# Adding eight gated experts of a token block: one VectorE reduction in place of four GpSimd additions

**Profiler page.** One profiled execution on the slowest core, in us unless ns is written; L12 is line 12 of the kernel. 1 busy time (PEld: TensorE's weight loads), 2 busy tenths in 40 slices (PEclk: granted clock), 3 DMA queues, 4 the chain that ended last, 5 costly groups with the idle time before them and its releaser, 6 DMA issues.

```text
span 4842.1 us, 91861 instructions
## 1 busy us (share of the span) xinstructions
PE 4476.9 (92%) x33764; PEld 1441.2 (30%) x33764; DVE 3143.6 (65%) x7464; ACT 3926.8 (81%) x4129; POOL 1826.1 (38%) x2056
## 2 busy tenths in 40 slices
PE   3899999999999999999999999999999999999994
PEld 1133323333223333223333223333222333232322
DVE  6366666766666766666766666766666766666544
ACT  0888888888888888888888888888888888888980
POOL 2124444333444333444333444333434323434333
PEclk8999999999999999999999999999999999999995
DMA  1110111110111110111110111110111110010100
GB/s 55 45 38 21 40 40 37 45 44 19 41 40 36 45 44 19 40 40 37 45 45 19 40 44 33 45 45 26 33 45 31 45 45 27 32 45 27 40 14 9
DMA packets 82288, 176.48 MB, mean 36 GB/s; under 512 B 6160, under 2 KB 7640, under 8 KB 81824
## 3 DMA queue, kind: packets, MB, share of 16 engines
q1 hardware_dynamic: 81824, 170.29, 11.2%
HBM read 86.31 MB, written 83.89 MB: 35 GB/s over the span
## 4 chain that ended last, share of the span: by engine, by line
PE 61%; POOL 15%; ACT 10%; DVE 6%; issue 6%; DMA 0%; SPq 0%; ACTq 0%; DVEq 0%; POOLq 0%
PE sums_acc L446 25%; ACT probs L578 10%; PE scores L426 9%; PE bank L472 8%; PE bank L519 6%; PE bank L535 4%; POOL hidden L627 4%; PE bank L484 3%; POOL normed_of L644 3%; POOL tokens_of L646 2%; POOL hidden L628 2%; POOL scratch L636 2%; PE bank L528 1%; POOL x L630 1%; PE bank L524 1%
## 5 line engine op out<-in xcount | busy, mean ns | idle before, releaser
L578 ACT ACTIVATE probs<-scores 128x1024 f32<-128x1024 f32 x4096 | 3921.2, 1034 | 782.9 <-PE scores L426 726.6
L446 PE MATMUL sums_acc<-probs,values 128*32 128x512 f32 x16384 | 2198.0, 609 | 0.2
L426 PE MATMUL scores<-queries,keys 32*128 32x512 f16 x8192 | 813.0, 387 | 79.2 <-ACT probs L578 27.2
L602 POOL TENSOR_TENSOR variance<-token_stats,eps 128x4 f32<-128x4 f32 x256 | 52.2, 204 | 1707.7 <-DVE token_stats L805 1707.7
L1018 DVE TENSOR_TENSOR hidden<-bank,gates_unscaled 128x512 f32<-128x512 f32 x512 | 353.4, 690 | 452.4 <-PE bank L535 394.2
L627 POOL TENSOR_TENSOR hidden<-hidden 128x512 f32<-128x512 f32 x256 | 376.8, 1472 | 305.0 <-DVE hidden L1018 300.6
L535 PE MATMUL bank<-w_expert,normed 128*128 128x512 f16 x1536 | 435.6, 394 | 52.9 <-DVE hidden L1018 47.9
L446 PEld LDWEIGHTS sums_acc<-probs,values 128*32 128x32 f32 x16384 | 323.3, 108 | 458.1 <-issue 443.5
L472 PE MATMUL bank<-padded,w_conv 128*128 128x512 f16 x1728 | 439.3, 389 | 20.1 <-DVE padded L796 12.9
L426 PEld LDWEIGHTS scores<-queries,keys 32*128 32x128 f16 x8192 | 206.1, 91 | 745.9 <-ACT probs L578 381.6
L519 PEld LDWEIGHTS bank<-w_project,hidden 128*128 128x128 f32 x2048 | 248.2, 195 | 158.7 <-issue 104.0
(11 more groups left out here) (164 smaller groups left out, 4463.6 us busy)
## 6 DMA issues: line engine op xcount, KB each, us to landing
key_rows<-turned SPq DMA_DIRECT2D x128, 256.0 KB
query_rows<-turned SPq DMA_DIRECT2D x128, 256.0 KB
keys<-key_rows SPq DMA_DIRECT2D x128, 256.0 KB
queries<-query_rows SPq DMA_DIRECT2D x128, 256.0 KB
image<-in_x SPq DMA_DIRECT2D x32, 512.0 KB, 3.3
out_image<-image_out SPq DMA_DIRECT2D x32, 512.0 KB, 3.0
sums<-in_conv_w SPq DMA_DIRECT2D x1, 576.0 KB
probs<-in_expert_w SPq DMA_DIRECT2D x1, 512.0 KB
```

What stands on the lines that cost most here:

```text
L426: last = nc.tensor.matmul(scores[pair % 3][:, head % 2 * HALF:(head % 2 + 1) * HALF], keys[rows, quad, 128 * blk:128 * (blk + 1)], queries ...
L446: last = nc.tensor.matmul(sums_acc[STRIP * head:STRIP * (head + 1), :], values[:, blk, 8 * (quad // 2) + 2 * head + quad % 2, :], probs[:, ...
L578: nc.scalar.activation(probs[:, at % RING, :], scores[at % 3][:, :], ACT.Exp, scale=SCORE_SCALE).then_inc(probs_ready, 1)
```

**Timings so far.**

| what | value |
|---|---|
| time, median of 3 runs | 4854.78 us (4854.27 to 4854.98) |
| the profiled execution: its own time | 4843.94 us |
| its span | 4842.1 us |
| granted TensorE clock, mean | 0.975 |
| TensorE matmul busy | 4476.9 us, 92% |
| ScalarE busy | 3926.8 us, 81% |
| VectorE busy | 3143.6 us, 65% |
| GpSimd busy | 1826.1 us, 38% |

**Task.**

```python
t = t + _L1_ffn_ref(_ln_t(t), router_w, router_b, expert_w, expert_b)
# _L1_ffn_ref:
router_probs = softmax(x @ router_w + router_b)
top_p, top_i = top_k(router_probs, 2)
top_p = top_p / sum(top_p)
expert_out = einsum('bnd,edc->bnec', x, expert_w) + expert_b
gathered = take_along_axis(expert_out, top_i[..., None], axis=2)
return einsum('bnk,bnkc->bnc', top_p, gathered)
```

**Modification.** The function `mix` goes from the GpSimd program to the VectorE program. It reduces the eight experts of a block with one `tensor_reduce` whose innermost axis runs over the eight experts, into a new tile `mixture`, and adds that to the block in `mixed` with a second instruction. It is issued right after VectorE has taken the second half of the block. VectorE's wait on `mixed_ready` goes; TensorE's stays.

```diff
+        mixture = sb("mixture", [128, C])
...
-            def mix(base, where, blk):
-                pool.wait_ge(job_taken, base + (where["expert", blk, 1] + 1))
-                pair = gated[:, blk % 2, :, :]
-                link(nc.gpsimd.tensor_tensor(pair[:, 0, :], pair[:, 0, :], pair[:, 1, :], ALU.add))
-                link(nc.gpsimd.tensor_tensor(pair[:, 0, 0:256], pair[:, 0, 0:256], pair[:, 0, 256:512], ALU.add))
-                link(nc.gpsimd.tensor_tensor(pair[:, 0, 0:128], pair[:, 0, 0:128], pair[:, 0, 128:256], ALU.add))
-                nc.gpsimd.tensor_tensor(mixed[:, blk, :], mixed[:, blk, :], pair[:, 0, 0:128],
-                                        ALU.add).then_inc(mixed_ready, 1)
...
-    (the eight calls of mix in the GpSimd step program)
...
+            def mix(blk):
+                link(nc.vector.tensor_reduce(mixture[:], gated[:, blk % 2, :, :]
+                                             .rearrange("p j (e c) -> p c (j e)", e=EXPERTS // 2), axis=AX.X, op=ALU.add))
+                nc.vector.tensor_tensor(mixed[:, blk, :], mixed[:, blk, :], mixture[:], ALU.add).then_inc(mixed_ready, 1)
...
-                elif kind == "expert" and j == 0:
-                    before_that(mixed_ready, BLOCKS * at + (i - 1))
...
                         gates_unscaled[:, i, 4 * j:4 * j + 4].unsqueeze(2).broadcast_to([128, 4, C]), ALU.mult))
+                    if j == 1:
+                        dve.wait_ge(job_taken, base + (number + 1))
+                        mix(i)
```

More of the change, by code:

```diff
@@ L654, in step_program @@
                 finish_phase, conv_phase = (phase + OFFSET["finish"]) % UNROLL, (phase + OFFSET["conv"]) % UNROLL
-                if "tail" in stages:
-                    mix(base, where, 7)
                 if "finish" in stages:
@@ L675, in step_program @@
                     make_angle(conv, conv_phase, 1)
[L676 to L679, removed]
                 if "conv" in stages:
@@ L682, in step_program @@
                     bias_residuals(conv, conv_phase, 1)
-                if "finish" in stages:
-                    mix(base, where, 3)
                 if "attend" in stages:
                     layer_rstd(1, step, 0)
-                if "finish" in stages:
-                    mix(base, where, 4)
                 if "attend" in stages:
                     scale_x1(step, 0)
-                if "finish" in stages:
-                    mix(base, where, 5)
-                    mix(base, where, 6)
                 pool.sem_clear(pool_step)
```

**Effect.** The edit cost 3.7% of the run time.

The changed kernel took 5030.92 us (5027.79 to 5036.67, four runs), against 4854.88 us before: a ratio of 1.0368, 95% interval 1.0355 to 1.038. It is slower by 176 us, and the time lies above the range that was given.

What follows compares the result with a forecast made beforehand. TensorE was taken to bound nearly all of an image's about 150 us; 4.6 us added less 3.3 us removed gave 1.3 us an image, 40 us slower, so 4895 us, between 4825 and 4975.

Steps and rivals of the forecast that it cites:

- What goes: TensorE's waits for GpSimd, 2.2 us an image at the image transpose and 1.07 us by the seventh expert half, vanish: 102 us.
- The price of a block: On VectorE, reduction up to 2.0 us, addition 0.3 and two self-waits 0.1: 1.6 to 2.4 us a block, 1.9 in the middle.
- the sign of dear steps: An operation stepping through its inputs took 0.39 us for only 128 elements, so the reduction was allowed up to 2.0 us.
- What reaches TensorE of the first three blocks: Among the first seven expert halves, three blocks add 5.7 us to VectorE, of which about 3 reach TensorE.
- some 3 us of idle time: VectorE's free time among the first seven expert halves, beside the normalisation and the image's splitting.
- The rest hides: VectorE's work for blocks after the sixth hides behind TensorE's 2.07 us period, adding nothing.
- The sum: Per image, 4.6 us added and 3.3 us removed: 1.3 us an image, 40 us slower.
- The way to the other side: Reduction only 1.2 us, VectorE's two-input operations shorter: some 2 us added, 3.3 removed, 4815 us; faster by over 0.2%: chance 0.25.

**Why the prediction was wrong.**

The direction was right, the size was not: 40 us slower was forecast, at most 120, and 176 was measured. The step that failed is how much of the new work on VectorE reaches TensorE: 4.6 us an image was forecast, and 9.7 us was measured. The main cause is the reduction's length: it reads each channel's eight experts 512 bytes apart and takes 1965 ns, on an engine that has almost no free time where the first blocks stand and which TensorE must wait for. With the same reduction over the same 1024 numbers in memory order (it then sums eight neighbours and not the eight experts of a channel), and nothing else changed, it took 1220 ns and the kernel 4844.7 us, the time of before within the interval. So the 745 ns of each of eight reductions, 6.0 us an image, carry 186 us, the whole loss and 10 us more.

**What goes: right in kind, a little too small.** I said that TensorE's waits for GpSimd, 2.2 us an image ahead of the image transpose and 1.07 us in the expert groups, would go, 102 us in all. They went. With only the short addition left on VectorE, and the sum over the other seven experts left out, the kernel took 4725.6 us, 127 us less than before, or 4.1 us an image. What I left out is the clock: in 11 of 26 steps of the kernel before, TensorE's granted clock fell behind the long wait for GpSimd, and groups 56 to 58 together took some 1.5 us longer, 0.65 us an image in the mean. That went with the wait. One reading of the trace was off: the 1.91 us for which VectorE waits for GpSimd stand before the fifth expert half, the first half of the third block, and not before the seventh.

**The price of a block: inside the bound, too low in the middle.** I gave 1.6 to 2.4 us and reckoned with 1.9 (the middle of the two is 2.0). It was 1965 ns and 399 ns, with two short waits 2.4 us: the upper end. The row that I used as the sign of dear steps, a 128-element product at 0.39 us, doesn't carry that: an addition of 128 elements side by side took 0.29 us alone and 0.58 us in the mean of the first three blocks, because that of the second block, beside GpSimd's bias addition, took 1.24 us. The upper bound came out by luck of the example.

**What reaches TensorE of the first three blocks: the step that failed most.** I allowed VectorE "some 3 us of idle time" among the first seven expert halves, and let 3 of 5.7 us through. In groups 44 to 47 VectorE was busy for 7.39 of 8.58 us, so 1.2 us were free. The two blocks there brought 5.44 us and the stretch grew by 5.07. The idle time that I had counted lay behind the crowd: in groups 47 and 48 VectorE was idle for 2.8 of 5.6 us, but 1.91 us of that was the wait for GpSimd that the change takes away. It seems that I used it twice, as a wait that goes and as room for the new work. A kernel with only these three blocks on VectorE lost 6.1 us an image in groups 46 to 50, 1.0 us of it because in 17 of 26 steps TensorE's granted clock stayed low for longer and these groups took 1.5 us more.

**"The rest hides": wrong as well.** The seventh and eighth block were to hide behind TensorE's period of 2.07 us; the groups where they show, 63 and 2, grew by 2.0 us an image. The fifth and sixth, which I had priced together with the fourth at 1.6 us, added 0.8 us at groups 60 and 62. Taking a bank, reducing, adding and taking the next is 0.69, 1.97, 0.29 and 0.68 us with short waits: the second bank is out 0.3 to 0.4 us after TensorE would start the next job. At group 63 the copy of the attention sums stands behind a reduction, and TensorE waits 1.28 us for it. This copy I did not look at; over the run the wait of the attention sums for it came to 84.3 us of TensorE time that did not exist before.

**The sum.** By group, in the traces, the reduction added this to the kernel with the short addition alone:

| blocks | forecast, us an image | measured | measured with the reduction in memory order |
|---|---|---|---|
| first three | 3.0 | 6.0 | 2.9 |
| fourth to sixth | 1.6 | 1.7 | 0.3 |
| seventh and eighth | 0 | 2.0 | 0.7 |

The sum of the forecast is 4.6, that of the measurement 9.7 (305 us by the run times). Of the first 1220 ns of each reduction, 9.8 us of VectorE time an image, 119 us reached the end, or 3.8 us an image; of the next 745 ns, 6.0 us an image, 186 us did, nearly all of it. This is a balance of two unequal parts. In groups 46 to 50, 2.2 us more of reduction cost 3.1 us: 0.6 us because the second block's addition, now beside GpSimd's bias addition, took 1.24 and not 0.62 us, and 0.3 us by TensorE's clock. Elsewhere 3.7 us more cost 2.6 us. The slack takes the first part of new work, and what comes on top counts about in full. So a price that was 0.5 us too low per block weighed the more.

**The way to the other side** that I named, a reduction of 1.2 us, would give 4815 us by my sum, 10 us below the range that I gave; the kernel with the reduction in memory order, at 1220 ns, was measured at 4844.7.

The Trainium skill says on its page "SBUF — State Buffer", section "Door 1: The DMA port swizzle", that SBUF has lines of 16 bytes and that each access that crosses to a new line pays a penalty. The runs agree: 1965 against 1220 ns for 1024 numbers, 0.73 ns more a number, when each read is 512 bytes from the last.

The effect of the steps and of the place is shown by these runs; that it is the lines of the memory which make the steps dear is not, as no other step length was tried. A layout in which a channel's experts lie side by side and are truly summed was not tried; it would move the 512-byte steps, or others, into VectorE's gating instruction.

**What to carry to other kernels.**

Before work goes to an in-order engine whose results others wait for, add up its busy time over just the groups where the new work will stand, before the first waiter; the engine's share of the whole span (65% here) and idle time some groups later say little. Once the free time of a stretch is used up, each further microsecond costs about a microsecond (186 us for the 191 us that the steps added here), so price an instruction at its upper bound there. And read a reduction's access pattern: the same 1024 numbers took 1220 ns in memory order and 1965 ns at 512-byte steps, and this was the difference between a loss of 176 us and the time of before. Last, look at what a fallen clock does behind a new wait of TensorE: here it added 1.5 us to some of the steps.

**What the runs showed of the hardware.**

**VectorE and GpSimd side by side.** The same addition of two 128-element SBUF operands took 0.29 us where GpSimd was quiet and 1.24 us while GpSimd's bias addition ran (from 2475.43 for 1.26 us). In the mean it was 578 ns in a kernel with only the first three blocks on VectorE, of which the second alone met that bias addition, and 292 ns in one with only the last five. The other way round, one of VectorE's polynomial steps over 1024 elements fell from 1508 ns to 1217 when GpSimd's additions were gone, and GpSimd's bias addition from 2125 to 1710 ns. The Trainium skill's page "SBUF — State Buffer", section "Who interferes with whom", says that a VectorE instruction with two SBUF inputs contends with a GpSimd instruction that reads SBUF; the traces agree. This gave VectorE back some time, which my sum left out; it is small beside the 19 us an image that the change put on it.

**TensorE's clock after the new wait.** In one step of the kernel after TensorE stood still for 2.16 us, from 2469.1 to 2471.2 us of the trace, and the granted clock then fell to about half. Busy time by stretch of that kernel (us in the stretch; busy us of TensorE, its weight loads, VectorE, ScalarE and GpSimd; granted clock; DMA share and GB/s):

```profile
2463.85:2468.00 4.15, 4.15 (x34) 0.94 (x31) 3.58 (x4) 3.88 (x4) 0.77 (x1) 1.00 0.26 97
...
2472.40:2474.20 1.80, 1.80 (x12) 0.20 (x8) 1.76 (x3) 1.68 (x2) 1.80 (x2) 0.50 0.28 100
2474.20:2475.70 1.50, 1.50 (x11) 0.34 (x7) 1.47 (x2) 0.26 (x1) 1.42 (x2) 0.55 0.08 30
```

At 0.50, which is 1.2 of 2.4 GHz, the eight matmuls of the sums took 1.94 us and not 1.07, and the three of the expert job 1.42 and not 0.82. In this step that cost nothing: VectorE worked on without a gap, and TensorE then waited 1.46 us for it. Over the whole run the mean granted clock was 0.970 after, 0.975 before, 0.981 with the reduction in memory order, and 0.966 with the first three blocks on VectorE.

In other steps it did cost time. In five of the 26 steady steps the mean granted clock of group 48 was 0.50 to 0.58, behind the second wait, and the stretch of groups 44 to 50 took 22.3 to 22.4 us and not 20.9: 0.3 us a step in the mean, some 9 us of the 176. Group 48 of a step without and of one with it, in the kernel after:

```profile
2026.50:2028.58 2.08, 2.08 (x15) 0.47 (x16) 0.76 (x2) 0.45 (x1) 0.48 (x1) 1.00 0.03 8
...
3080.76:3084.57 3.81, 3.81 (x16) 0.59 (x16) 0.99 (x2) 0.00 (x0) 0.47 (x1) 0.50 0.00 0
```

TensorE is busy for the whole of both groups, so the group is as long as its work at the clock that it has. With the reduction in memory order, where TensorE's waits in these groups were 1.42 and 1.36 us, the clock was 1.00 in groups 44 to 50 of all 26 steps. The kernel before had the same behind its wait for GpSimd of 2.1 us. Groups 56 and 57 of a step without, then of one of the 11 steps with it:

```profile
2989.14:2993.22 4.08, 1.97 (x20) 0.68 (x16) 2.27 (x11) 2.02 (x3) 3.77 (x6) 1.00 0.00 0
2993.22:2995.30 2.08, 2.08 (x19) 0.47 (x15) 1.83 (x3) 1.94 (x2) 0.29 (x1) 1.00 0.00 0
...
3134.74:3139.50 4.76, 2.65 (x20) 0.98 (x16) 2.49 (x11) 2.02 (x3) 4.05 (x6) 0.82 0.00 0
3139.50:3142.41 2.91, 2.91 (x19) 0.51 (x15) 1.60 (x3) 1.94 (x2) 0.00 (x0) 0.70 0.00 0
```
